# Sandwich layer (attention, then a quantised FFN): order of DMA requests at the FFN group borders, place of the weight folding, buffer of the third key group, shape of the down-weight loads

## What was changed

- At a group border SyncE asks for the next group's weight rows 1 and 2 ahead of the last residual tile and of the next group's first three residual tiles; those three are now asked for with row 6 of their own group.
- The 16 fold products stand behind all turns and the values of 28 tiles; `wq` is asked for behind the fourth store of `xt_d` instead of the first, `wk` behind the fifth (and the 22nd normed tile) instead of the second.
- The third key group (tokens of group 5) is loaded into `xqh` (a part of `tq`), when the stores of `xt_d` are done; the fifth group's load is asked for before the fourth's.
- The down weights come in 24 loads of 256 KB (2 KB rows), two with each of rows 4 to 15, instead of 4 loads of 1536 KB (1 KB rows) with rows 6, 8, 10 and 12.

```diff
--- before.py
+++ after.py
@@ -45,10 +45,11 @@
 
 def xq_load(s, what, g):
 
+    odd = g % 2
     if what == "k":
         o = KORD.index(g)
-        return o // 2 if s == 0 else 7 + o // 2
-    return (3 if s == 0 else 10) + g // 2
+        return o // 2 - odd if s == 0 else 7 - odd + o // 2
+    return (3 if s == 0 else 10) - odd + g // 2
 
 
 def build_nc():
@@ -211,6 +212,11 @@
     WB11, WB12, WB21, WB22, WT1, WT2 = range(6)
     WT3 = WB12
 
+    def wd_row(h):
+
+        q = 2 * (h // 12)
+        return wdb[:, :].rearrange("d (q h k) -> d q h k", q=6, h=12)[:, q:q + 2, h % 12, :]
+
     def wd_blk(q):
         return wdb[:, q * 6144:(q + 1) * 6144]
 
@@ -251,6 +257,7 @@
     x_turned, x_placed = sem("x_turned"), sem("x_placed")
     xt_st = [sem(f"xt_st{i}") for i in range(2)]
     x1_st = sem("x1_st")
+    xh_ld = sem("xh_ld")
     xq_ld = [sem(f"xq_ld{i}") for i in range(2)]
     t1_set, t2_set, t3_set, t4_set = sem("t1_set"), sem("t2_set"), sem("t3_set"), sem("t4_set")
     v_mm, v_ev = sem("v_mm"), sem("v_ev")
@@ -291,6 +298,10 @@
 
 
 
+    def xk_of(s, o):
+
+        return xqh if s == 0 and o == 2 else xq[KORD[o] % 2][:, :]
+
     def x_tile(s, i):
 
         return 4 * VORD[s][i // 4] + i % 4
@@ -386,20 +397,28 @@
 
     def sync_xk(e, s, o):
 
-        if o >= 2:
+        if s == 0:
+            if o == 2:
+                e.wait_ge(xt_st[0], 16 * 4)
+                e.wait_ge(xt_st[1], 16 * 4)
+            else:
+                done = 1 if o == 4 else o - 1
+                e.wait_ge(k_mm, 8 * done)
+                e.wait_ge(bt_add, 8 * done)
+                e.wait_ge(v_mm, 28)
+        elif o >= 2:
             e.wait_ge(k_mm, s * 64 + 8 * (o - 1))
             e.wait_ge(bt_add, s * 64 + 8 * (o - 1))
         else:
             e.wait_ge(p3_mm, 64)
-        if s == 0 and o == 2:
-            e.wait_ge(v_mm, 28)
-            e.wait_ge(xt_st[0], 16 * 4)
-            e.wait_ge(xt_st[1], 16 * 4)
         if s > 0:
             e.wait_ge(x1_st, 16 * (4 * o + 4))
             if o >= 2:
                 e.wait_ge(v_mm, s * NT + 4 * (o - 1))
-        sync_turn(e, s, KORD[o])
+        if s == 0 and o == 2:
+            e.dma_start(out=xqh, in_=xt_d[5]).then_inc(xh_ld, 16)
+        else:
+            sync_turn(e, s, KORD[o])
 
     def sync_ring(e, n):
 
@@ -454,7 +473,7 @@
                 e.wait_ge(av_mm, s * NT)
                 e.dma_start(out=mt[:], in_=mt_d).then_inc(mt_ld, 16)
                 e.dma_start(out=wv2[:], in_=wv_d).then_inc(wv2_ld, 16)
-            for o in range(2, NG):
+            for o in (2, 4, 3, 5, 6, 7) if s == 0 else range(2, NG):
                 sync_xk(e, s, o)
                 if o == 7:
                     for i in range(3):
@@ -550,23 +569,21 @@
                 e.wait_ge(wd_cast, 16 * NH)
             for h in range(3, NH):
                 sync_gu(e, g, h)
-                if h == 6 and g == 0:
-                    for k in range(3):
+                if h == 6:
+                    for k in range(8 * g, 8 * g + 3):
                         sync_z(e, k)
-                if h in (6, 8, 10, 12) and g == 0:
-                    q = (h - 6) // 2
-                    e.dma_start(out=wd_blk(q).rearrange("d (h k) -> d h k", h=12),
-                                in_=wd_d[12 * (q // 2):12 * (q // 2) + 12].rearrange("h d k -> d h k")[:, :, 512 * (q % 2):512 * (q % 2) + 512]).then_inc(wd_ld, 16)
+                if g == 0 and 4 <= h < 16:
+                    for k in (2 * h - 8, 2 * h - 7):
+                        e.dma_start(out=wd_row(k), in_=wd_d[k].rearrange("d (q k) -> d q k", q=2)).then_inc(wd_ld, 16)
             if g + 1 < NCG:
                 sync_x2(e, g + 1)
                 sync_gu(e, g + 1, 0)
-            for i in range(8):
-                if i == 5 and g + 1 < NCG:
+            for i in range(3, 8):
+                if i == 7 and g + 1 < NCG:
                     sync_gu(e, g + 1, 1)
-                if 8 * g + i + 3 < 64:
-                    sync_z(e, 8 * g + i + 3)
-                if i == 5 and g + 1 < NCG:
-                    sync_gu(e, g + 1, 2)
+                sync_z(e, 8 * g + i)
+            if g + 1 < NCG:
+                sync_gu(e, g + 1, 2)
         for i in range(3):
             e.wait_ge(out_st[i], 16 * ((64 - i + 2) // 3))
 
@@ -601,8 +618,6 @@
             e.wait_ge(k_sq, (s + 1) * 64 - 2 + 2 * j)
         elif s > 0 and pos > 0 and j < 2:
             e.wait_ge(k_sq, s * 64 + 8 * pos - 2 + 2 * j)
-        elif s == 0 and i in (20, 21):
-            e.wait_ge(mt_ev, 14 + 2 * j)
         elif i >= 2:
             e.wait_ge(v_ev, n - 1)
         elif s > 0:
@@ -625,7 +640,9 @@
                 e.wait_ge(vec_ev, 3)
             else:
                 e.wait_ge(mt_ld, 16 * s)
-        if s > 0 or o >= 2:
+        if s == 0 and o == 2:
+            e.wait_ge(xh_ld, 16)
+        elif s > 0 or o >= 2:
             e.wait_ge(xq_ld[g % 2], 16 * xq_load(s, "k", g))
         for ee in range(8):
             k = 8 * o + ee
@@ -637,7 +654,7 @@
                 e.wait_ge(k_sq, s * 64 + k - 3)
             for c in range(8):
                 ins = e.matmul(out=pk_of(ee), lhsT=mt[:, c * 1024 + ee * 128:c * 1024 + (ee + 1) * 128],
-                               rhs=xq[g % 2][:, c * 512:(c + 1) * 512], start=(c == 0), stop=(c == 7))
+                               rhs=xk_of(s, o)[:, c * 512:(c + 1) * 512], start=(c == 0), stop=(c == 7))
             ins.then_inc(k_mm, 1)
             if ee == 3 and o > 0:
                 pe_stats(e, s, o - 1)
@@ -674,14 +691,14 @@
                            start=(ee == 0), stop=(ee == 7))
         ins.then_inc(vec_mm, 1)
 
-    def pe_fold(e, first):
-
-        for k in range(first, first + 4):
+    def pe_fold(e):
+
+        for k in range(16):
             m, hf = k // 2, k % 2
             if k >= 4:
                 e.wait_ge(mt_ev, k - 3)
             elif k % 2 == 0:
-                e.wait_ge(v_ev, 19 + k // 2)
+                e.wait_ge(v_ev, 27 + k // 2)
             for ee in range(8):
                 ins = e.matmul(out=pk_of(k), lhsT=wks[:, ee * 1024 + m * 128:ee * 1024 + (m + 1) * 128],
                                rhs=wqs[:, ee * 1024 + hf * 512:ee * 1024 + (hf + 1) * 512],
@@ -690,20 +707,12 @@
 
     def pe_projections(e, s):
         if s == 0:
-            for i in range(22):
+            for i in range(NT):
                 pe_turn(e, i)
-                if i >= 2:
+                if 2 <= i < 30:
                     pe_values(e, 0, (i - 2) // 4, (i - 2) % 4)
             pe_vecs(e)
-            for i in range(22, 26):
-                pe_fold(e, 4 * (i - 22))
-                pe_turn(e, i)
-            for i in range(4):
-                pe_values(e, 0, 5, i)
-            for i in range(26, NT):
-                pe_turn(e, i)
-                if i < 30:
-                    pe_values(e, 0, 6, i - 26)
+            pe_fold(e)
         for o in range(8):
             if s > 0 and o < 7:
                 for j in range(4):
@@ -934,7 +943,7 @@
         n, i, pr = fn(g, r), r % 2, r - 24
         if pr == 0:
             e.wait_ge(h_a, g * NH + 12)
-            e.wait_ge(wd_ld, 64)
+            e.wait_ge(wd_ld, 16 * NH)
         x_free(e, n, g, r)
         for h in range(12):
             ins = e.matmul(out=px[i], lhsT=hact[:, h * 1024 + pr * 128:h * 1024 + (pr + 1) * 128],
@@ -1172,13 +1181,13 @@
                     if i == 8:
                         e.wait_ge(small_ld, 16)
                         e.activation(out=bqkb[:], in_=bqk[:], func=AF.Copy).then_inc(bqk_cast, 1)
-                    if i == 21:
+                    if i == NT - 1:
                         e.wait_ge(vec_mm, 3)
                         for q, dst in ((0, wvec[:]), (1, uvec[:]), (2, c0[:])):
                             src = pvec[:, 8 * q:8 * q + 8] if q < 2 else pvec[:, 16:17]
                             e.activation(out=dst, in_=src, func=AF.Copy).then_inc(vec_ev, 1)
-                    if 21 <= i < 25:
-                        for k in range(4 * (i - 21), 4 * (i - 20)):
+                    if i == NT - 1:
+                        for k in range(16):
                             e.wait_ge(mt_mm, k + 1)
                             e.activation(out=mt[:, (k // 2) * 1024 + (k % 2) * 512:(k // 2) * 1024 + (k % 2 + 1) * 512],
                                          in_=pk_of(k), func=AF.Copy).then_inc(mt_ev, 1)
@@ -1348,7 +1359,7 @@
         sq, bt = accs[o % 2], accb[o % 2]
         for c in range(8):
             k = 8 * m + c
-            src = xq[g % 2][:, c * 512:(c + 1) * 512]
+            src = xk_of(s, o)[:, c * 512:(c + 1) * 512]
             if c == 0:
                 e.tensor_scalar(out=bt[:], in0=src, scalar1=uvec[:, 0:1], scalar2=None,
                                 op0=ALU.mult).then_inc(bt_add, 1)
@@ -1588,17 +1599,6 @@
                                             scalar2=bqk[:, ee:ee + 1], op0=ALU.mult, op1=ALU.add).then_inc(bqw_set, 1)
                     if i >= 4:
```

(19 more changed lines are left out.)

## The program it belongs to

```python
def attn(t, W_qkv, b_qkv):                 # t [16, 4096, 1024]
    qkv = einsum('bnd,ed->bne', t, W_qkv) + b_qkv
    Q, K, V = qkv[:, :, :1024], qkv[:, :, 1024:2048], qkv[:, :, 2048:]
    scores = einsum('bqd,bkd->bqk', Q, K) / sqrt(1024)
    return einsum('bqk,bkv->bqv', softmax(scores), V)

def ffn(x, w_gate, w_up, w_down):          # integer weights / 127, hidden 3072
    h = silu(x @ wg.T) * (x @ wu.T)
    return h @ wd.T

x = x + layernorm(attn(layernorm(x), W_qkv, b_qkv))
x = x + layernorm(ffn(layernorm(x), w_gate, w_up, w_down))
```

## Where the time went without the edit

| what | value |
|---|---|
| timed, median (lowest) | 4094.64 us (4092.97) |
| the profiled execution: its time, and the span of its slowest core (core 1) | 4120.65 us, 4119.1 us |
| spans of the eight cores | 4110.3, 4119.1, 4073.3, 4086.3, 4085.8, 4079.6, 4077.4, 4085.5 us |
| mean granted TensorE clock, cores 0 and 1 / the others | 0.983 / 0.990 to 0.991 |
| TensorE busy (core 1) | 3979.9 us, 97% |
| TensorE's wait for `ring<-wc_d`, core 1 / 2 / 5 | 40.4 / 32.2 / 35.4 us, 8 waits each |
| of it in group 0 of the FFN, behind `wdb<-wd_d` (core 1) | 5.7 us, one wait |
| TensorE's wait for `xq<-xt_d`, core 1 / 2 / 5 | 6.9 / 3.0 / 5.4 us |
| granted clock from 250 to 350 us, core 1 / 2 | 0.81 / 1.00 |
| DMA share of the 16 engines: 50 to 90 us / 204 to 224 us (core 1) | 0.99 / 0.99 |

### Its profile

One profiled execution on the slowest core, in us unless ns is written; L12 is line 12 of the kernel. 1 busy time (PEld: TensorE's weight loads), 2 busy tenths in 40 slices (PEclk: granted clock), 3 DMA queues, 4 the chain that ended last, 5 costly groups with the idle time before them and its releaser, 6 DMA issues.

```text
span 4119.1 us, 60504 instructions; the slowest of 8 cores (4073.3 to 4119.1 us)
## 1 busy us (share of the span) xinstructions
PE 3979.9 (97%) x18634; PEld 1810.4 (44%) x18634; DVE 2178.7 (53%) x3468; ACT 1391.9 (34%) x2505; POOL 234.3 (6%) x339
## 2 busy tenths in 40 slices
PE   6999999999999999999999999999999999999998
PEld 3444444444444444444444344444444444444443
DVE  4455565555555655656555445454645454454545
ACT  4554343333423350505050332323132323323231
POOL 0000000000000001010101040000000000000000
PEclk9988999999999999999999999999999999999999
DMA  9354545454546757574847645444443535455441
GB/s 227 120 191 146 167 153 164 152 165 152 174 144 143 154 145 194 151 199 140 197 153 183 220 121 166 135 150 143 142 154 116 170 114 172 120 167 133 153 148 67
DMA packets 302258, 639.39 MB, mean 155 GB/s; under 512 B 142976, under 2 KB 161408, under 8 KB 297856
## 3 DMA queue, kind: packets, MB, share of 16 engines
q1 hardware_dynamic: 255792, 476.12, 39.6%
q0 software_dynamic: 46160, 159.40, 13.4%
HBM read 472.92 MB, written 162.53 MB: 154 GB/s over the span
## 4 chain that ended last, share of the span: by engine, by line
PE 90%; DMA 4%; DVE 2%; issue 2%; ACT 1%; SPq 0%; DVEq 0%; POOL 0%; ACTq 0%; POOLq 0%
PE xw L853 21%; PE pvk L639 5%; PE pvk L614 5%; PE yv L904 4%; PE xw L923 4%; PE xw L869 4%; PE yv L885 4%; PE xw L894 4%; PE xw L913 3%; PE yv L877 3%; PE xw L729 3%; PE yv L746 3%; PE xw L756 3%; PE xw L791 3%; PE xw L780 3%; PE yv L771 3%
## 5 line engine op out<-in xcount | busy, mean ns | idle before, releaser
L853 PE MATMUL xw<-v,p 128*128 128x512 bf16 x4096 | 891.2, 379 | 0.0
L853 PEld LDWEIGHTS xw<-v,p 128*128 128x128 bf16 x4096 | 400.8, 98 | 481.4
L1423 DVE TENSOR_TENSOR xw<-xw,s 128x512 f32<-128x512 f32 x352 | 246.2, 699 | 484.7 <-PE xw L923 367.9
L1099 ACT ACTIVATE yv<-xw 128x512 f32<-128x512 f32 x352 | 205.1, 583 | 543.3 <-PE xw L869 238.6
L1417 DVE TENSOR_TENSOR yv<-xw,s 128x512 f32<-128x512 f32 x352 | 244.4, 694 | 238.7 <-PE xw L780 203.5
L1440 DVE TENSOR_TENSOR acc<-acc,p 128x1024 f32<-128x1024 f32 x248 | 301.7, 1216 | 10.7 <-ACT p L1110 6.1
L1649 DVE SCALAR_TENSOR_TENSOR hact<-xw,silu 128x512 bf16<-128x512 f32 x192 | 132.8, 691 | 328.3 <-ACT silu L1248 328.3
L1091 ACT ACTIVATE s<-yv 128x512 f32<-128x512 f32 x352 | 210.4, 598 | 231.4 <-PE yv L904 106.2
L904 PE MATMUL yv<-tq,ring 128*128 128x512 bf16 x768 | 203.2, 388 | 51.0 <-DMA ring<-wc_d 40.4
L639 PE MATMUL pvk<-xq,mt 128*128 128x512 bf16 x1024 | 242.8, 400 | 6.9 <-DMA xq<-xt_d 6.9
L1242 ACT ACTIVATE silu<-yv 128x512 bf16<-128x512 f32 x192 | 114.8, 598 | 367.5 <-PE yv L877 367.4
(11 more groups left out here) (182 smaller groups left out, 5348.1 us busy)
## 6 DMA issues: line engine op xcount, KB each, us to landing
ring<-wc_d SPq DMA_DIRECT2D x192, 512.0 KB, 4.3
ring<-wc_d SPq DMA_DIRECT2D x192, 384.0 KB, 3.3
ring<-kc_d SPq DMA_DIRECT2D x128, 512.0 KB, 4.6
ring<-kc_d SPq DMA_DIRECT2D x128, 384.0 KB, 3.6
tt<-t SPq DMA_DIRECT2D x64, 512.0 KB, 5.1
z_d<-tt POOLq DMA_DIRECT2D x64, 512.0 KB, 3.2
tt<-z_d SPq DMA_DIRECT2D x64, 512.0 KB, 3.7
out<-tt POOLq DMA_DIRECT2D x64, 512.0 KB, 3.0
```

What stands on the lines that cost most here:

```text
L853: ins = e.matmul(out=xw[j % 2][:, hf * 512:(hf + 1) * 512], lhsT=p[:, ti * 1024 + j * 128:ti * 1024 + (j + 1) * 128], rhs=v[:, ti * 1024 + ...
L1423: e.tensor_tensor(out=pw[i], in0=px[i], in1=s5[i][:], op=ALU.add).then_inc(wb_set, 1)
```

## A guess before measuring

TensorE, busy 97% of the span, bounds the kernel; 46 + 8 + 14 + 7 = 75 us on core 1, 38 + 8 + 14 + 3 = 63 on core 2; 64 off 4094.64 gives 4030 us, range 4004 to 4060.

## On the chip

The edit saved 1.4% of the run time.

The changed kernel took 4034.25 and 4035.13 us (middle 4034.7), the kernel before 4094.64 and 4092.97; the ratio is 0.9856, 95% interval 0.9813 to 0.9898.

What follows compares the result with a forecast made beforehand.

Steps and rivals of the forecast that it cites:

- The borders: Seven FFN borders: waits for weight row 3 and slow clock go; 46 us on core 1, about 38 on core 2.
- The opening: Kernel start: with folding last and its weights late, about 14 us of waits and 2 us of clock go; 14 taken.
- The third key group: In the keys: its load, early and into free room, removes 3.0 to 6.9 us; 7 core 1, 3 core 2.
- The down weights: FFN group 0: smaller, spread loads remove the wait of 5.7 us, with its clock about 8 us.
- The strongest way to the other side: Opening and FFN: wk late for the fold, ring rows late in every group, 8 us a group lost, about 4100 us.
- The stretch at clock 0.81: Cores 0 and 1: if this slow-clock stretch also goes, up to 28 us more.

## Review

### Why the forecast came near the time, and which of its steps failed

The changed kernel took 4034.7 us, 60 below the 4094.64 us of before; the forecast was 64 below, 4030 us. That the two are so near is in part luck: the step on the opening of the kernel failed, and misses of the other sign made up for it. The main cause is the order of requests at the seven FFN borders: with that order alone put back into the changed kernel it took 4084.0 us, 49 us more, and the FFN 1834.2 instead of 1783.9 us; put alone into the kernel before, the new order took 46.5 us off the FFN and 39 off the time.

**The borders (forecast 38 to 46 us, measured 49).** The forecast said that row 3 of the next group's weights is asked for behind residual tiles which wait for stores, that TensorE waits 4 to 6 us for it and then runs two blocks at half clock. That is what happened: before, TensorE waited 4.58 us at the first border of core 1 and its next two blocks of four matmuls took 1.87 and 1.82 us instead of 1.03, that is at 1.2 GHz where full clock is 2.4. After, the request leaves 11 us earlier, and of 40.4 us of ring waits 1.0 is left. The term was too small. On core 2 a border cost 6.9 us by the mean distance from border to border (226.9 us before, 220.0 after), while its mean wait of 4.5 us and the 1.6 us of two slow blocks give 6.1. The third block is slow as well at most borders; before, core 2, the first one:

```profile
2489.30 1.86 PE L904 MATMUL yv<-tq,ring 128*128 128x512 bf16 x4 [4.47 <-DMA ring<-wc_d]
2490.96 1.91 PE L923 MATMUL xw<-x,ring 128*128 128x512 bf16 x4
2492.66 1.87 PE L869 MATMUL xw<-x,ring 128*128 128x512 bf16 x4
```

Seven times 6.9 is 48. The Trainium skill, "TensorE: Matmul & The Clock Gate", part 1, says that idleness puts the array's clock back to half until it has been busy again. The slow blocks behind these waits agree with it.

**The opening (forecast 14 us less, measured 4.5 us more).** This is the step that failed. The forecast took it that with the folding of the weights last, and its two weights `wq` and `wk` loaded late, the token tiles would come in time and TensorE's waits for them (11.22 and 2.56 us) would go; it feared only that `wk` might come too late. It came too early: it was asked for at 105 us, while the last token tiles were loading, one tile's load took 35.9 us, and TensorE waited 12.43 us for it at 125 us, where before it had waited 11.22 us at 78 us. The wait moved and was not removed; the folding, whose 28 us of products before stood between tiles and gave them time to arrive, no longer did so. The wait of 2.56 us for the last tile stayed, too, at 2.55. With `wk` asked for six tiles later (and with it the one store of tokens that stands behind it in the queue), that tile's load took 19.0 us, TensorE's waits for tiles fell from 41.2 to 29.5 us on core 1, the keys started at 178.2 instead of 191.6 us and the kernel took 4021.8 us. Even so the opening was only 8.9 us shorter than before the change (187.1 us), not 14: the 2.55 us stayed, and a new wait of 1.05 us for the last part of the folded matrix came. So the 14 us were too much for any of these kernels, and for the one that was forecast even the sign was wrong. The Trainium skill, "DMA: Bandwidth & Descriptors", section "Queues, rings and completion order", has each DMA engine take turns between the queues it has work for. The tile's load of 35.9 us on SyncE's queue beside `wq` and `wk` on GpSimd's fits that.

**The third key group (forecast 3 to 7 us less by its new buffer, measured 8.4 us less by another part).** This step named the wrong cause. The key part fell from 141.6 to 133.2 us, but with the old buffer and order put back it stayed at 133.2 us (kernel 4030.65 us), and with only the folding and the requests for its weights put back it was 141.9 us, though the new buffer was there. By the rows, what freed the wait is the folding behind the values (no run moved it without its weights' requests): the last token store leaves at 161.4 us, 33 us ahead of the keys, with the store of the value weights; before, both left 2 us after the first key matmul together with that of the folded matrix `mt`, and DMA was at 0.99 from 204 to 224 us. So the folding's new place, with its weights asked for late, costs 4.7 us ahead of the keys and gives 8.7 in them; with both put back the kernel took 4040.55 us, 6 more.

**The down weights (forecast 8 us, measured 5 in the stage and 2 in the time).** The forecast took core 1's wait of 5.7 us, with some 2 us of clock behind it, for all cores; in the same execution core 2 waited 1.0 us there and the other six 2.7 to 4.7. With the four large loads back in the changed kernel the FFN was 5.1 us longer and the kernel took 4036.7 us.

**The strongest way to the other side** (`wk` late for the folding, and ring rows late in every group because down weights and residual tiles are now asked for among them) did not happen: after, no FFN group but the first has a ring wait on any core, and that one is 1.8 us at most.

The total came out near the forecast because misses met: the opening was forecast 18 us too good, the FFN (46 us for the two parts on core 2, measured 51) and the keys (3, measured 8) together 10 us too poor, and the slowest core gained 5 us more than the 55 that the stage medians add up to. That last part is within the spread of the kernel before itself, which took 4091 us beside the other kernels.

**The stretch at clock 0.81** on cores 0 and 1 in the profile before (from 224 us to past 350 us) was left open in the forecast, with up to 28 us to gain if it went. It belongs to that execution, which took 4120.65 us where the timed ones took 4093 and 4095, so next to nothing of it could come off 4094.64. What sets it off is not settled. In the kernel before with the border order alone changed it stood on cores 4 and 5 in the opening; with the folding and the requests for its weights put back, where core 1 waited 9.1 us for its third key group, it did not come.

### What to carry to other kernels

In an in-order request queue, look for a request that waits for a store and stands ahead of one that the bottleneck engine needs next: here moving it cost nothing and gave 7 us at each of seven places. A load that is not needed yet is not free to ask for early: beside loads that are needed now it delays them, so place it behind the last of those, and check by its landing time that it still comes before its use. A gain read in one stage can belong to a part of the change made in another; only undoing the parts one by one told which.

### What the runs showed of the hardware

Besides full and half clock the profile showed a granted clock of 0.81, with 64 key matmuls in 16.96 us instead of 13.97, on two neighbouring cores at once, for some 150 us of dense work or more (cores 0 and 1 before, cores 4 and 5 with the border order alone), while the die's other two were at 0.99 and 1.00 (before) and at 0.89 to 1.00 in stretches that hold waits of TensorE (border order alone). The Trainium skill, "TensorE: Matmul & The Clock Gate", part 1, tells of a peak-current limit that holds a whole die at 13/16. The level agrees, but here two cores of a die had it and the other two did not. Keys took 20 us more on those cores in the profile before, and began 14 to 18 us later than the median of the cores with the border order alone.
